# Attention and the last tile's chain in a new order on every engine, and two experts ranked early

## The chip, the cores and the metric

The kernel runs on eight NeuronCores of one Trainium2 chip, all eight at once, in one launch. Each core has a matrix engine (TensorE, PE in the rows), VectorE (DVE), ScalarE (ACT), GpSimd (POOL) and SyncE (SP), which here only starts transfers. The engines run their own instruction streams in order and meet at semaphores. The metric is the device time in microseconds of the slowest core; lower is better.

## What is computed

One transformer block with modulation: layer norm, causal attention with 16 heads of 8 columns and rotary positions, a gated residual, a second layer norm, and a mixture of 8 experts of which each takes the 128 tokens with the highest affinity (top k over the 512 tokens). Batch 4, 512 tokens, width 128, inner width 512, float32.

```
q, k, v = heads(h @ Wq.T), heads(h @ Wk.T), heads(h @ Wv.T)
q = q * cos + rotate_half(q) * sin          # k alike
scores = einsum('bhqd,bhkd->bhqk', q, k) * SCALE      # causal
out = einsum('bhqk,bhkd->bhqd', softmax(scores), v)
x = x + ga * (out @ Wo.T)
h = layernorm(x) * (1 + cb) + sb
affinity = softmax(einsum('bsd,ed->bse', h, gate_w)).transpose(0, 2, 1)
gating, idx = top_k(affinity, 128)           # per expert
x_in = h[bidx, idx]
y = (silu(x_in @ w_gate) * (x_in @ w_up)) @ w_down     # per expert
x = x + gb * zeros.at[bidx, idx].add(gating[..., None] * y)
```

## The kernel before

Two cores share one batch entry; both do all of its attention and each one half of the output columns of the experts. Everything stays on the core. There is no scheduler: the order on each engine is written out by hand, as a list of calls in the body of that engine, and the eight banks of PSUM are dealt out by a table (BANKS, L68), in which each use of a bank has its place. `when_free` makes an engine wait until the earlier uses of the bank are read, `when_full` until it is written, `when_read` until it has been read.

Attention is cut into eleven units (UNITS, L44): a unit is a tile of 128 query rows and one, two or four of the four sets of heads. Units 0 and 1 are tile 1 with two sets each, unit 2 is tile 0 with all four, units 3 to 6 are tile 2 (384 columns of keys), units 7 to 10 tile 3 (512 columns). Each unit uses the four row groups of TensorE at once, each with a bank of its own, so that a unit holds four of the eight banks. It goes through these steps:

- `first_scores` (L668): scores with the queries as rows (L645) and the causal mask added by small matmuls (L649), into four banks;
- `take_maxima` (VectorE, L1088): the maximum of each row, four reductions out of these banks;
- `turn_maxima` (L700): transposes of the maxima; `place_maxima` (VectorE, L1096) adds them into spare rows of the queries, so that the second product gives scores less their maximum;
- `second_scores` (L674, matmuls L663), transposed, into four other banks;
- `exponentiate` (ScalarE, L487) into SBUF; `mask_unit` (GpSimd, L360) zeroes the diagonal tile's upper half;
- `weigh` (L703, matmuls L722): the product with the values; the sum of the weights comes out in a column of its own. `copy_out` (ScalarE, L495) frees the bank.

The tiles are then finished in three groups: tiles 0 and 1, tile 2, tile 3. `finish` on TensorE issues the named steps of a group: heads (L753), normed (L758), project (L763), centred (L768), route (L773). Between them stand VectorE's `norm_output`, `add_residual`, `centre`, `take_logits` and `take_affinity`, ScalarE's copies and `soften`, and GpSimd's `invert` and `normalise`. Ahead of the last group's steps stand pairs of dummy matmuls (`finish_warm`, L604).

After the last affinity, experts are ranked: an expert's affinities are spread over the partitions by TensorE (L860), VectorE compares (`rank_tokens`, L1204, four instructions), TensorE counts (`count`, L885), and VectorE makes one-hot rows (`place_tokens`, L1222), with which TensorE gathers the tokens (L899). Then come the gate, up and down products of the expert (L927, L939, L953) and the scatter (L969), over eight experts. The weights of an expert (640 KB) are fetched once the mask of a unit is done.

## Time and profile before

| | before |
|---|---|
| median of three runs | 121.81 us (121.76 to 122.95) |
| the profiled execution | 122.47 us |
| its span on the slowest core (1) | 119.7 us |
| spans of the eight cores | 118.4 to 119.7 us |
| TensorE busy | 104.3 us (87%) |
| VectorE busy | 76.0 us (63%) |
| ScalarE busy | 53.2 us (44%) |
| GpSimd busy | 35.6 us (30%) |

The span is what the profiler saw between the first and the last instruction of a core; 2.77 us of the execution lie around it. In the chain that ended last TensorE has 72%, VectorE 15%, ScalarE 6%. Shares of busy time are averages over stages; a wait is to be read in its stage.

### The profile page before, as it was taken

The numbers are of one execution on the slowest core, as the hardware profiler recorded it, in microseconds if no ns is written. First come the engines' busy times: TensorE is split into PE (matmuls) and PEld (weight loads), VectorE is DVE, ScalarE is ACT, GpSimd is POOL, SyncE is SP. The second block draws the span as 40 slices with busy tenths as digits, with TensorE's granted clock in tenths as the row PEclk, the third lists the DMA queues.
The fourth block names the chain that finished last, engine by engine and source line by source line (L and its number), as shares of the span: only waits on it lengthen the run. The fifth ranks groups of instructions, "written<-read, shape, count | busy, mean of one in ns | idle before, by whom it ended". The sixth has DMA issues, their size and how long they took to land.

```text
span 119.7 us, 4145 instructions; the slowest of 8 cores (118.4 to 119.7 us)
## 1 busy us (share of the span) xinstructions
PE 104.3 (87%) x1686; PEld 83.5 (70%) x1686; DVE 76.0 (63%) x261; ACT 53.2 (44%) x122; POOL 35.6 (30%) x88
## 2 busy tenths in 40 slices
PE   0489989998999989899996754999999999999981
PEld 0358779776677568678883422479898998999960
DVE  5846499763775297597213443694988978879331
ACT  4533761660616543562987327114423333333320
POOL 6230496232093102204354446000023033033120
PEclk9999999999859999999999996569999999999999
DMA  3892000046206553634500000000000000000001
GB/s 98 140 257 75 0 5 5 3 149 173 121 5 214 158 140 151 227 83 165 198 5 5 0 0 0 0 0 5 0 3 5 0 0 5 0 0 5 0 0 47
DMA packets 2610, 7.34 MB, mean 61 GB/s; under 512 B 416, under 2 KB 928, under 8 KB 2592
## 3 DMA queue, kind: packets, MB, share of 16 engines
q1 hardware_dynamic: 2448, 7.07, 20.0%
q8 instruction: 13, 0.21, 0.7%
q14 instruction: 5, 0.04, 0.1%
q10 hardware_dynamic: 144, 0.01, 0.1%
HBM read 6.95 MB, written 0.13 MB: 59 GB/s over the span
## 4 chain that ended last, share of the span: by engine, by line
PE 72%; DVE 15%; ACT 6%; issue 4%; POOL 1%; DVEq 0%; ACTq 0%
PE bank L645 9%; PE bank L663 9%; PE bank L722 8%; PE bank L939 7%; PE bank L927 6%; PE bank L634 5%; PE bank L899 5%; DVE maxima L1088 4%; PE bank L649 4%; PE bank L604 3%; PE bank L953 3%; ACT probs L487 3%; PE bank L969 3%; PE bank L885 2%; DVE beats L1204 2%
## 5 line engine op out<-in xcount | busy, mean ns | idle before, releaser
L1088 DVE TENSOR_REDUCE maxima<-bank 128x1 f32<-128x384 f32 (+3 forms) x44 | 25.6, 636 | 9.4 <-PE bank L649 9.4
L487 ACT ACTIVATE probs<-bank 128x512 f32<-128x512 f32 (+1 forms) x44 | 21.0, 565 | 13.4 <-PE bank L663 13.4
L360 POOL TENSOR_SCALAR_AFFINE_SELECT probs<-probs 128x512 f32<-128x512 f32 x16 | 9.9, 635 | 32.5 <-ACT probs L487 32.5
L645 PE MATMUL bank<-k_sets,q_pairs 32*128 32x256 f32 (+3 forms) x128 | 17.1, 466 | 0.2
L1204 DVE SCALAR_TENSOR_TENSOR beats<-bank,affinity,later 128x512 bf16<-128x512 f32 (+3 forms) x32 | 15.7, 547 | 1.4 <-PE bank L860 1.4
L663 PE MATMUL bank<-q_pairs,k_sets 32*128 32x128 f32 x320 | 13.0, 285 | 1.3 <-DVE q_pairs L1096 0.7
L663 PEld LDWEIGHTS bank<-q_pairs,k_sets 32*128 32x128 f32 x320 | 10.8, 186 | 2.8 <-DVE q_pairs L1096 1.1
L722 PE MATMUL bank<-probs,v_sb 128*32 128x128 f32 x320 | 11.5, 290 | 0.9 <-ACT probs L487 0.9
L645 PEld LDWEIGHTS bank<-k_sets,q_pairs 32*128 32x128 f32 x128 | 8.5, 184 | 3.3 <-DVE maxima L1088 1.2
L577 ACT ACTIVATE x_exp<-bank,modulate 128x128 f32<-128x128 f32 x8 | 3.7, 457 | 16.0 <-PE bank L899 16.0
L432 POOL CAST y_parts<-y 128x64 bf16<-128x64 f32 x7 | 1.7, 236 | 30.2 <-DVE y L1250 30.2
L722 PEld LDWEIGHTS bank<-probs,v_sb 128*32 128x32 f32 x320 | 8.7, 115 | 2.1 <-issue 1.3
L927 PE MATMUL bank<-x_exp,weights 128*128 128x128 f32 x64 | 9.2, 287 | 0.0
L939 PE MATMUL bank<-x_exp,weights 128*128 128x128 f32 x64 | 9.1, 286 | 0.0
L649 PEld LDWEIGHTS bank<-bits_sb 32*128 32x128 bf16 x256 | 6.9, 94 | 3.1 <-issue 2.3
L939 PEld LDWEIGHTS bank<-x_exp,weights 128*128 128x128 f32 x64 | 7.8, 191 | 1.4 <-issue 1.4
L649 PE MATMUL bank<-bits_sb 32*128 32x64 bf16 (+3 forms) x256 | 8.4, 199 | 0.0
L1241 DVE TENSOR_TENSOR inner<-bank,silu 128x512 f32<-128x512 f32 (+1 forms) x9 | 5.7, 633 | 4.2 <-PE bank L939 4.1
L927 PEld LDWEIGHTS bank<-x_exp,weights 128*128 128x128 f32 x64 | 7.7, 191 | 0.5
L594 ACT ACTIVATE silu<-bank 128x512 f32<-128x512 f32 (+1 forms) x9 | 4.9, 550 | 6.8 <-PE bank L927 6.8
L604 PE MATMUL bank<-ident_b 128*128 128x512 bf16 x16 | 6.0, 475 | 2.0 <-DVE o_norm L1106 0.6
L899 PE MATMUL bank<-onehot,xn_parts 128*128 128x128 bf16 x96 | 7.1, 226 | 0.1
(140 smaller groups left out, 167.8 us busy)
## 6 DMA issues: line engine op xcount, KB each, us to landing
weights<-in_expert_w SPq DMA_DIRECT2D x8, 640.0 KB, 4.6
rope_sb<-in_rope SPq DMA_DIRECT2D x2, 256.0 KB, 6.5
x_sb<-in_x SPq DMA_DIRECT2D x1, 256.0 KB, 2.7
attn_sb<-in_attn_w SPq DMA_DIRECT2D x1, 256.0 KB, 5.3
wmod_sb<-in_wmod SPq DMA_DIRECT2D x1, 256.0 KB, 6.6
wmod_sb<-in_wmod SPq DMA_DIRECT2D x1, 128.0 KB, 2.9
attn_sb<-in_attn_w SPq DMA_DIRECT2D x1, 128.0 KB, 6.3
out_x<-result SPq DMA_DIRECT2D x1, 128.0 KB, 1.7
```

The costliest lines, as they stand in the source:

```text
L360: last = pool.affine_select(out=w, in_=w, compare_op=ALU.is_ge, fill=0.0, base=0, pattern=[[0, RT], [1, 128]], channel_multiplier=-1)
L487: act.activation(probs[:, u % 4, i, 0:width(u)], bank[:, bank_of("exp", u, i), 0:width(u)], ACT.Exp, scale=SCALE).then_inc(free[bank_of("e ...
L604: pe.matmul(bank[:, k, :], ident_b[:, :], ident_b[:, :].unsqueeze(1).to_broadcast([128, T, 128]), start=True, stop=True)
L645: last = pe.matmul(at[:, n, :], q_pairs[rt, j // 2, t * 128:(t + 1) * 128], k_sets[rt, j, 0:128 * (t + 1)], start=(n == 0), stop=False)
L649: last = pe.matmul(at[:, slot, 128 * t + 32 * c:128 * (t + 1)], shifted[rt, 96 - 32 * c:224 - 32 * c], causal[rt, 0:128 - 32 * c], start=F ...
L663: last = pe.matmul(at[:, slot, kt * 128:(kt + 1) * 128], k_sets[rt, j, kt * 128:(kt + 1) * 128], q_pairs[rt, j // 2, t * 128:(t + 1) * 128 ...
L722: last = pe.matmul(bank[rows(i), k, column:column + 128], v_sb[:, kt, SETS * i + j, :], probs[:, u % 4, i, at:at + 128], start=(u == WEIGH ...
L899: last = pe.matmul(bank[:, 2, 0:SLOTS], xn_parts[:, t, n, :], onehot[:, e % 2, t, :], start=(t == 0 and n == 0), stop=(t == T - 1 and n == ...
L927: last = pe.matmul(tiles_of(to)[:, k, :], weights[:, e, k * 128:(k + 1) * 128], x_exp[:, e % 2, :], start=True, stop=True)
L939: last = pe.matmul(tiles_of(to)[:, k, :], weights[:, e, INNER + k * 128:INNER + (k + 1) * 128], x_exp[:, e % 2, :], start=True, stop=True)
L1088: dve.tensor_reduce(to, scores, AX.X, ALU.max).then_inc(free[bank_of("max", u, i)], 1)
L1204: last = dve.scalar_tensor_tensor(out=beats[:, e % 2, t, 0:width], in0=bank[:, 0, t * 128:S], scalar=affinity[:, t, e:e + 1], in1=later[:, ...
```

## The change

All lists of calls are new, and so is the table of banks. What follows is what they do.

- **Maxima ahead.** `first_scores` and `take_maxima` of a unit run two to five units ahead of its `second_scores`. The order of first scores is now 0, 1, 2, 4, 5, 3, 6, 7, 10, 8, 9, that of second scores 0, 1, 2, 3, 4, 6, 5, 7, 8, 9, 10.
- **Masks over all sets at once.** In units with several sets one matmul per 32 rows covers all sets, with the causal pattern repeated by a stride of zero.
- **The start.** The late half of the queries is projected behind the first scores of unit 0, the values behind the second scores of unit 0. The gates are issued ahead of the second scores of unit 0.
- **The last tile.** The dummy matmuls stand behind the steps instead of ahead of them, in other numbers. The copy and turning of the residual's own half (`copy_own`, `turn_halves`, `copy_halves`) and ScalarE's table load move ahead of the ranking. `centre` centres before it takes the variance.
- **Experts 0 and 1 early.** Their affinities of tiles 0 to 2 are spread and compared before the last tile's affinity is there (`spread_early`, `rank_early`); then only the last tile is compared (`rank_rest`), in two instructions. What tokens of the last tile lose against earlier ones is counted by three more small matmuls (losers).
- **Gather.** It waits for each tile's one-hot rows instead of for all four, and the transposes of the split affinity (`turn_parts`) stand behind the gating sums and wait for the ranking of expert 1.

In the rows of the order, a row is an engine's instruction with its line, what it writes and reads, the size of one, and how many of them follow one another.

TensorE's start of attention before (h_t, attn_sb: the projections; k_sets, q_pairs: first scores; bits_sb: the masks; the last row is the values):

```order
L634 MATMUL bank<-h_t,attn_sb 128x256 x8
L645 MATMUL bank<-k_sets,q_pairs 128x256 x8
L649 MATMUL bank<-bits_sb 128x128 x4
L649 MATMUL bank<-bits_sb 128x96 x4
L649 MATMUL bank<-bits_sb 128x64 x4
L649 MATMUL bank<-bits_sb 128x32 x4
L649 MATMUL bank<-bits_sb 128x128 x4
L649 MATMUL bank<-bits_sb 128x96 x4
L649 MATMUL bank<-bits_sb 128x64 x4
L649 MATMUL bank<-bits_sb 128x32 x4
L687 MATMUL bank<-attn_sb,h_t 128x128 x4
```

And the same place now:

```order
L680 MATMUL bank<-h_t,attn_sb 128x256 x6
L700 MATMUL bank<-k_sets,q_pairs 128x256 x8
L704 MATMUL bank<-bits_sb 128x2x128 x4
L704 MATMUL bank<-bits_sb 128x2x96 x4
L704 MATMUL bank<-bits_sb 128x2x64 x4
L704 MATMUL bank<-bits_sb 128x2x32 x4
L680 MATMUL bank<-h_t,attn_sb 128x256 x2
```

Two projections moved behind unit 0, and its 32 mask instructions became 16 of twice the width.

TensorE around the gates before (probs, v_sb: a weighing; wmod_sb, sc: the gates; q_pairs first: second scores, here of unit 2):

```order
L722 MATMUL bank<-probs,v_sb 32x128 x16
L738 MATMUL bank<-wmod_sb,sc 128x128
L741 MATMUL bank<-sc,wmod_sb 64x1 x2
L613 MATMUL bank<-sc,wmod_sb 128x1 x2
L663 MATMUL bank<-q_pairs,k_sets 128x128 x16
```

And now, where the second scores are those of unit 0 (ident, maxima: transposes of maxima; attn_sb, h_t: the values):

```order
L755 MATMUL bank<-ident,maxima 128x128
L802 MATMUL bank<-wmod_sb,sc 128x128
L805 MATMUL bank<-sc,wmod_sb 64x1 x2
L660 MATMUL bank<-sc,wmod_sb 128x1 x2
L718 MATMUL bank<-q_pairs,k_sets 128x128 x16
L742 MATMUL bank<-attn_sb,h_t 128x128 x4
L755 MATMUL bank<-ident,maxima 128x128
```

The gates moved ahead by two units, and the values stand behind them.

VectorE from the last tile's centring to the ranking of expert 0 before (beats, beaten: comparisons and their sums):

```order
L1127 TENSOR_SCALAR x_centred<-x,moments 128x128
L1136 SCALAR_TENSOR_TENSOR logits<-bank,rstd,logit_shift 128x8
L1141 TENSOR_REDUCE soft<-logits 128x1
L1146 RECIPROCAL soft<-soft 128x1
L1148 TENSOR_TENSOR affinity<-soft 128x8
L1204 SCALAR_TENSOR_TENSOR beats,beaten<-bank,affinity,later 128x512
L1204 SCALAR_TENSOR_TENSOR beats,beaten<-bank,affinity,later 128x384
L1204 SCALAR_TENSOR_TENSOR beats,beaten<-bank,affinity,later 128x256
L1204 SCALAR_TENSOR_TENSOR beats,beaten<-bank,affinity,later 128x128
```

And now, from the early comparisons on:

```order
L1240 SCALAR_TENSOR_TENSOR beats,beaten<-bank,affinity,later 128x128
L1246 TENSOR_TENSOR fixed<-small_sb,beaten 128x3
L1215 SCALAR_TENSOR_TENSOR logits<-bank,rstd,logit_shift 128x8
L1220 TENSOR_REDUCE soft<-logits 128x1
L1240 SCALAR_TENSOR_TENSOR beats,beaten<-bank,affinity,later 128x384
L1240 SCALAR_TENSOR_TENSOR beats,beaten<-bank,affinity,later 128x256
L1225 RECIPROCAL soft<-soft 128x1
L1227 TENSOR_TENSOR affinity<-soft 128x8
L1240 SCALAR_TENSOR_TENSOR beats,beaten<-bank,affinity,later 128x128
L1246 TENSOR_TENSOR fixed<-small_sb,beaten 128x3
L1253 TENSOR_SCALAR losers,below<-bank,affinity 128x384
L1256 SCALAR_TENSOR_TENSOR beats,beaten<-bank,affinity,later 128x128
```

The comparisons of 512 columns are gone for experts 0 and 1; three of 384, 256 and 128 columns stand ahead of the last logits, two between the last logits and the last affinity.

The core of the diff:

```diff
-    max:0:0=5 max:0:1=6 max:0:2=3 max:0:3=4 v:0=7 max:1:0=1 max:1:1=5 max:1:2=0
+    k_turned:1=3 max:0:0=5 max:0:1=6 max:0:2=0 max:0:3=4 q_turned:1=1 q:1=3 max:1:0=5
...
                 else:
-                    slot, c = divmod(n - steps, RT)
-                    last = pe.matmul(at[:, slot, 128 * t + 32 * c:128 * (t + 1)],
-                                     shifted[rt, 96 - 32 * c:224 - 32 * c], causal[rt, 0:128 - 32 * c],
-                                     start=False, stop=(n == 5 * steps - 1))
+                    c = n - steps
+                    last = pe.matmul(at[:, :, 128 * t + 32 * c:128 * (t + 1)], shifted[rt, 96 - 32 * c:224 - 32 * c],
+                                     causal[rt, 0:128 - 32 * c].unsqueeze(1).to_broadcast([ROWS, steps, 128 - 32 * c]),
+                                     start=False, stop=(c == RT - 1))
...
+            def spread_early(e):
+
+                k = SPREAD_IN[e]
+                when_free(pe, "spread", e)
+                pe.wait_ge(aff_ready, 2)
+                for t in range(T - 1):
+                    last = pe.transpose(tiles_of(k)[:, t, :], affinity[:, t, e:e + 1].to_broadcast([128, 128]), ident[:, :])
+                last.then_inc(early_spread, 1)
...
             first_scores(0)
-            project_values()
+            project(1, 1, "q_turned")
+            project(1, 0, "q")
             pe.wait_ge(k_ready, 4)
             pe.wait_ge(q_ready, 2)
             first_scores(1)
+            first_scores(2)
             turn_maxima(0, 0)
-            first_scores(2)
+            finish("gates", 0)
             second_scores(0, 0)
+            project_values()
             turn_maxima(1, 1)
             pe.wait_ge(late_keys, 4)
             pe.wait_ge(late_queries, 2)
-            first_scores(3)
+            first_scores(4)
             second_scores(1, 1)
             turn_maxima(2, 2)
-            first_scores(4)
+            first_scores(5)
             weigh(0, (0,))
-            finish("gates", 0)
+            first_scores(3)
             second_scores(2, 2)
-            first_scores(5)
+            first_scores(6)
...
             finish("heads", 1)
             weigh(5, (7,))
-            second_scores(9, 6)
+            finish("normed", 1)
+            second_scores(10, 6)
+            finish("project", 1)
             weigh(5, (8,))
-            finish("normed", 1)
-            finish("route", 0)
-            second_scores(10, 6)
             weigh(6, (9,))
-            finish("project", 1)
+            finish("centred", 1)
             weigh(6, (10,))
-            finish_warm(2, "heads", 2)
-            finish("centred", 1)
-            finish_warm(2, "normed", 2)
             finish("route", 1)
-            finish_warm(2, "project", 2)
-            finish_warm(2, "centred", 2)
-            finish_warm(2, "route", 2)
...
+            finish("heads", 2)
+            keep_warm(2)
+            finish("normed", 2)
+            keep_warm(1)
+            finish("project", 2)
+            spread_early(0)
+            spread_early(1)
+            finish("centred", 2)
+            keep_warm(1)
+            finish("route", 2)
+            turn_halves()
+            keep_warm(3)
...
+            def rank_early(e, t):
+
+                if t == 0:
+                    dve.wait_ge(early_spread, e + 1)
+                    dve.wait_ge(consts, 4)
+                width = S - 128 - t * 128
+                last = dve.scalar_tensor_tensor(out=beats[:, e % 2, t, 0:width], in0=bank[:, SPREAD_IN[e], t * 128:S - 128],
+                                                scalar=affinity[:, t, e:e + 1], in1=later[:, 0:width],
+                                                op0=ALU.is_le, op1=ALU.mult, accum_out=beaten[:, e, t:t + 1])
...
+            def rank_rest(e):
+
+                of = SPREAD_IN[e]
+                dve.wait_ge(aff_ready, 3)
+                dve.tensor_scalar(losers[:, e, :], bank[:, of, 0:S - 128], affinity[:, T - 1, e:e + 1], None,
+                                  ALU.is_lt, ALU.add, accum_out=below[:, e:e + 1]).then_inc(early_below, 1)
+                dve.wait_ge(aff_spread, e + 1)
+                dve.scalar_tensor_tensor(out=beats[:, e % 2, T - 1, 0:128], in0=bank[:, LAST_IN[e], 0:128],
+                                         scalar=affinity[:, T - 1, e:e + 1], in1=later[:, 0:128],
+                                         op0=ALU.is_le, op1=ALU.mult, accum_out=beaten[:, e, T - 1:T]).then_inc(beats_ready, 1)
```

## Rows read from the trace of the kernel before

**Rows 1.** Spans of the cores: span and mean granted TensorE clock.
```profile
core 0: 118.4 us, clock 0.986
core 1: 119.7 us, clock 0.957
```

**Rows 2.** Page, 40 slices: granted TensorE clock in tenths, one digit a slice.
```profile
PEclk9999999999859999999999996569999999999999
```

**Rows 3.** Chain of waits (start us, us, what): first scores of units 3 and 10.
```profile
21.48 0.96 PE bank L645 x3
...
23.26 0.89 PE bank L663 x24
...
51.70 0.93 PE bank L645 x4
...
53.66 1.45 PE bank L722 x48
```

**Rows 4.** Timeline of TensorE (start us, us, line): first scores of units 6 and 9.
```profile
36.28 0.83 PE L645 MATMUL bank<-k_sets,q_pairs 32*128 32x384 f32 x8
36.93 0.32 PE L649 MATMUL bank<-bits_sb 32*128 32x128 bf16 x16
...
48.17 1.14 PE L645 MATMUL bank<-k_sets,q_pairs 32*128 32x512 f32 x8
49.13 0.32 PE L649 MATMUL bank<-bits_sb 32*128 32x128 bf16 x16
49.39 0.33 PE L700 MATMUL bank<-ident,maxima 128*128 128x128 f32 x1
```

**Rows 5.** The projections' line: shortest, median and longest instruction in ns.
```profile
L634 PE MATMUL bank<-h_t,attn_sb x16: 379/512/767, 8.0 to 13.0; 128*128 128x256 f32 x16
```

**Rows 6.** Timelines of VectorE and TensorE: paired queries and first scores.
```profile
12.72 0.62 DVE L1059 TENSOR_SCALAR q_pairs<-qk,small_sb 128x256 f32<-128x256 f32 x2
...
13.35 1.15 PE L645 MATMUL bank<-k_sets,q_pairs 32*128 32x256 f32 x16
```

**Rows 7.** Timeline of TensorE: in brackets the idle time before and its releaser.
```profile
17.57 0.30 PE L700 MATMUL bank<-ident,maxima 128*128 128x128 f32 x1 [0.32 <-DVE maxima L1088]
...
29.96 1.15 PE L663 MATMUL bank<-q_pairs,k_sets 32*128 32x128 f32 x26 [0.62 <-DVE gate_floor L1071]
...
64.17 1.13 PE L722 MATMUL bank<-probs,v_sb 128*32 128x128 f32 x32 [0.72 <-ACT probs L487]
```

**Rows 8.** Timeline of TensorE: masks of unit 2.
```profile
19.14 0.87 PE L649 MATMUL bank<-bits_sb 32*128 32x64 bf16 x57
```

**Rows 9.** Page, costliest groups: busy us, mean ns, idle before.
```profile
L1088 DVE TENSOR_REDUCE maxima<-bank 128x1 f32<-128x384 f32 (+3 forms) x44 | 25.6, 636 | 9.4 <-PE bank L649 9.4
```

**Rows 10.** Timeline of VectorE: a unit's reductions, the last affinity, a ranking.
```profile
37.29 1.95 DVE L1088 TENSOR_REDUCE maxima<-bank 128x1 f32<-128x384 f32 x4 [1.80 <-PE bank L649]
...
73.09 0.17 DVE L1148 TENSOR_TENSOR affinity<-soft 128x8 f32<-128x8 f32 x1
...
75.30 0.61 DVE L1204 SCALAR_TENSOR_TENSOR beats<-bank,affinity,later 128x384 bf16<-128x384 f32 x1
```

**Rows 11.** Chain of waits: the last tile, from its last copy to the first expert.
```profile
65.37 0.27 ACT o_raw L495
65.69 0.61 PE bank L604 x2
...
68.07 0.24 DVE logits L1136
...
69.31 0.21 DVE x L1113
...
71.25 0.60 PE bank L604 x2
...
78.21 0.75 DVE onehot L1222 x4
...
80.95 1.04 PE bank L927 x8
```

428 lines of the change are left out of this document (249 added, 179 removed).

## The prediction

> **What bounds the kernel now.** I read the spans of the cores first, then the page, then the chain of waits, then the timelines of TensorE, VectorE and ScalarE around the places where the chain changes engine. The profiled execution is core 1's, 119.7 us long; core 0 needs 118.4 [rows 1]. The page's clock line has two stretches at half of full speed (1.2 instead of 2.4 GHz): slices 10 and 11, about 32 to 35.8 us, and slices 24 to 26, about 73 to 79.4 [rows 2]. Core 0 has only a short one of the second kind. Three stages matter. Attention runs from 13.35 us (first scores) to 65.37 (copy of the last output), 52.0 us [rows 6, 11]. The chain of the last tile runs from there to the first expert's gate matmul at 80.95, 15.6 us [rows 11]. The experts take the rest, 38.75 us; the change leaves their loop alone but for its first count and gather, so I carry the 38.75 over.
>
> In attention TensorE also looks busy throughout, but that is partly an illusion: a row-tiled matmul that waits for its bank counts as busy between its neighbours. The proof is that equal work takes unequal time. Unit 6 (one set, 384 wide) needs 0.97 us from its first score matmul to its last mask, unit 9 (512 wide) 1.28, of which the first 0.1 overlaps the work before: 1.2 [rows 4]. Unit 3, the same work as 6, takes from 21.48 to 23.26, and unit 10, the same as 9, from 51.70 to 53.66 [rows 3]. In between, single late matmuls sit among the masks: one of the four banks was still being read. VectorE at that moment reduces the unit before (four reductions of 384 columns take 1.95 us [rows 10], longer than the 0.97 of TensorE for the same unit). Six of the eight late units (3, 4, 5, 7, 8, 10) show such an excess, from 0.81 at the first to 0.76 at the last [rows 3], in sum **4.9 us**.
>
> **Attention, term by term.** The change computes the maxima of a unit two to five units before its exponentials, so that a bank's reader has more time, and deals out the banks anew.
>
> (a) The hidden waits: minus 4.9.
>
> (b) The gates. TensorE now issues them just before the second scores of unit 2, which then wait for VectorE's five gate steps: 0.62 us idle before the matmuls at 29.96 [rows 7], after about half a microsecond in which only a few of them got started. Afterwards they stand before the second scores of unit 0, which use other banks, and VectorE takes them only after unit 2's reductions. Minus 1.0. The gate steps, about as long as that idle time, then delay the placing of unit 1's maxima; the values' projection, moved to this place, covers most of it.
>
> (c) The early half-clock stretch follows that idle time on cores 1 and 7 alone. The worth of being without it is what separates core 1 from core 0: minus 1.3 [rows 1, 2].
>
> (d) Named waits in the rest of attention: three of a third of a microsecond for maxima, the first 0.32, and 0.72 before the last weighing for the exponentials of unit 10 [rows 7]. The second scores of unit 10 now go ahead of the weighing of units 8 and 9 (about 1.1 us each), which covers the four exponentials. I take minus 1.4 of the 1.7.
>
> (e) Masks. Units 0, 1 and 2 issued 32, 32 and 64 mask instructions; with all sets in one they issue 16 each, with the same columns. The rows give 0.87 us for 57 [rows 8], 15 ns each. If the count sets the time, 80 fewer save 1.2; if the columns do, nothing. By columns the 1280 of unit 2 at 2.4 GHz need 0.53 us, and 640 need 0.27, so I take minus 0.6, between both.
>
> (f) The start. Two of eight projections (late queries; two instructions each, of 0.38 us at full rate [rows 5]) move behind the first scores, plus 1.5; the first scores then wait only for the paired queries, the first of which is ready at about 13.03 (half of the 0.62 from 12.72), minus 0.3 [rows 6]. Plus 1.2 in all. By my estimate TensorE is idle there from about 12.0 to 13.05, when its first six projections are done.
>
> (g) New waits. I walked the new order with the durations above. The scores of unit 5 come 1.3 us of TensorE work after those of unit 4, whose reductions take 1.95 [rows 10]: 0.5. The scores of unit 6 want banks of unit 3, which VectorE reaches only after unit 5: 0.5. The second scores of unit 0 lose 0.3, four other places 0.2 to 0.3 each. Plus 2.2. The lower bound is nothing, the upper the 4.9 of (a) once more.
>
> Sum: 4.9 + 1.0 + 1.3 + 1.4 + 0.6 - 1.2 - 2.2 = **5.8 us less**. ScalarE stays ahead in that walk: its last exponentials are ready about 0.3 us before TensorE comes to weigh them. If that cover were gone, they would set the end, and the 0.72 of (d) came back.
>
> The new order has 40 stretches of one tile shape (scores, weighing, whole array) between first scores and last weighing, against 37. The rows show no price for it: the whole-array transpose at 49.39 starts before the last mask of 49.13 is over [rows 4]. The Trainium skill, TensorEngine Tiling (Array Packing), Key Properties, says that a change of tiling mode drains TensorE. By that rule the new order pays three more drains; by the row it pays nothing, and the sum stands on the row.
>
> **The last tile's chain.** The last weighing ends near 65.2, and the routing matmul of the last tile near 72.0, behind the warm-up pair at 71.25 [rows 11]: 6.8 us. Three pairs of warm-up matmuls stand on that way, each ahead of the step that all wait for, the first 0.61 and the last 0.60 us; and VectorE takes the tile before from its logits (68.07) to its affinity before it turns to the last residual (69.31), 1.2 us [rows 11]. Now the warm-ups stand behind the steps, and the logits and affinity of the earlier tiles fall into waits: minus 1.8 and minus 1.2, of which I give 0.4 back, since ScalarE now takes other copies first. So 4.2 to the routing. But VectorE ranks experts 0 and 1 in the gaps. Three early instructions for expert 0 have twice the columns of the 384 wide ranking (0.61 [rows 10]), so 1.2, and a fix of 0.1; they begin 0.1 after the centring and hold back the last logits by 0.6. Two for expert 1 hold back the last affinity by 0.5. Logits, exponential and affinity need 1.4. The last affinity is thus ready 4.2 + 0.6 + 1.4 + 0.5 = 6.7 after the weighing instead of 8.1 (73.09 and its 0.17 [rows 10]): minus 1.4.
>
> From there to the last one-hot (78.96) it took 5.7 us [rows 11]: four transposes, four rankings, a count, all at half clock. Now: the leftover early instruction and its fix 0.6, the losers' comparison, 128 columns of ranking 0.4, count 0.3, rank 0.2, one-hots 0.8 (0.75 [rows 11]). The losers' comparison (384 columns out of PSUM with a sum) is not in the trace. It lies between a reduction of that width (1.95 over 4, 0.49) and the ranking of that width (0.61) [rows 10]; I take 0.55. Together 2.85: minus 2.85. The six early transposes run while VectorE is on the statistics.
>
> From the last one-hot to the gate matmul (80.95) it took 2.0 us [rows 11]. The gather now starts per tile, but the parts' transposes, which stand ahead of the gate matmul, wait for expert 1's ranking (0.95 after the last one-hot). With them 1.5: minus 0.5. Silu's table load leaves this stretch; it lies beside the ranking.
>
> Sum: **4.7 us less**.
>
> **The total.** 5.8 + 4.7 = 10.5. For semaphore steps that my walk doesn't hold, and for half-clock stretches in a last-tile chain where TensorE still idles, I take back 0.8: 9.7 us. The profiled execution took 122.47 us (span 119.7, 2.77 around it), so 112.8; it stood 0.66 above the median of 121.81. Against the median I predict **112.1, rounded 112.0 us**.
>
> **The rivals.** First: VectorE becomes what attention waits for. The 44 reductions are busy for 25.6 us [rows 9]; with placing, gates, the first norm, residual and centring it has about 31 us to do before its last reduction, where the new order leaves 36. For it speaks that every bank of a score unit is freed by this queue; against it that the maxima run ahead: at each placing I walked, TensorE comes half a microsecond or more after it. If the 4.9 come back: 112.0 + 4.9 = 116.9. Chance 0.18. The Trainium skill, TensorEngine Tiling (Array Packing), PSUM Bottleneck, has this as a rule: after a fourfold gain by tiling, the copy out of PSUM may become the bottleneck. The trace of before agrees at the six late units; that the new order escapes it, no run here shows yet.
>
> Second: the clock. TensorE idles for a microsecond while it has just come to full rate (the projections' instructions go from 0.77 us down to 0.38 [rows 5]), and again in the last-tile chain. The early half-clock stretch of this trace came after 1.1 us of little work at the gates [rows 2, 7]. Two such stretches more, one of them reaching into the experts, cost half of their length each, 1.7 us for 3.4: 115.4. Chance 0.08.
>
> Third: the change doesn't do what it says. If the 1.9 us units are simply that dear, (a) and (g) both fall away: 4.9 - 2.2 = 2.7 more, 114.7. Units 6 and 9 speak against it. Chance 0.04.
>
> Fourth, the other side: scores and reductions run one after the other. If a unit's scores wait for all reductions of the unit before, and the placing for those of a unit still to come, each unit loses its four reductions, 1.95 us at 384 columns and about a quarter more at 512. Slower than before needs five of eleven units so, beyond the forecast; at seven it is 112 + 7 x 2.2 = 127.4. For it speaks that placings stand behind whole units' reductions in the new order; against it that the bank table gives no unit all four banks of its predecessor. Chance 0.03.
>
> Fifth, better: neither the 2.2 of (g) nor the 0.8 taken back: 109.0. Chance 0.07.
>
> **How the numbers follow.** The forecast keeps 0.60, with a range of its own from 109.5 to 114.5. The range 109.0 to 116.5 leaves out about half of the first rival, the fourth, and a little below. A measurement of this kernel tells about 1% from no change. All cases but the fourth are faster by more than that: faster 0.95, same 0.02, slower 0.03.
>
> **What would show it.** The score units of 384 columns take about 1 us and those of 512 about 1.25, wherever they stand; the last output is copied near 59 us; no half clock between 30 and 36; from the last weighing to the last affinity about 6.8 us, on to the last one-hot 2.9, on to the gate matmul 1.5; about 38.8 from there to the end. I am wrong if units still take 1.9, if VectorE's reductions stand back to back while TensorE waits, or if the experts' loop starts at half clock.

## The result and the profile after

The changed kernel takes 117.64 us against 122.22 in the same set (four runs each): ratio 0.9617, interval 0.9545 to 0.969. It is faster by 4.6 us, where 9.8 were forecast. A second set gave 117.54, ratio 0.9596 (0.9502 to 0.9689). Runs come in a faster and a slower state; here and below a median is of all runs of a set and a ratio of those in the faster state alone, so the two need not agree to the last tenth.

Spans and mean granted clock of three cores of the changed kernel, the counterpart of [rows 1], and the clock line of its page, of [rows 2]:

```profile
core 0: 113.1 us, clock 0.967
core 1: 115.8 us, clock 0.954
core 5: 114.3 us, clock 0.982
```

```profile
PEclk9999999999999999999995997559999999999999
```

The early half-clock stretch is gone; a new one stands in slice 21 and the late one is still there. The profiled execution took 117.59 us, 1.8 around the span of core 1.

Attention went much as walked. The timeline of TensorE, core 1: the masks of units 0 and 2 (these two answer [rows 8]), the first and last row of units 3, 6 and 10, and the scores of unit 9 (of [rows 3, 4]):

```profile
14.43 0.48 PE L704 MATMUL bank<-bits_sb 32*128 32x256 bf16 x16
...
18.46 0.70 PE L704 MATMUL bank<-bits_sb 32*128 32x384 bf16 x13
...
28.47 1.09 PE L700 MATMUL bank<-k_sets,q_pairs 32*128 32x384 f32 x8
...
29.44 0.26 PE L704 MATMUL bank<-bits_sb 32*128 32x96 bf16 x9
...
30.78 1.09 PE L700 MATMUL bank<-k_sets,q_pairs 32*128 32x384 f32 x5
...
31.72 0.61 PE L704 MATMUL bank<-bits_sb 32*128 32x32 bf16 x10
...
36.80 1.24 PE L700 MATMUL bank<-k_sets,q_pairs 32*128 32x512 f32 x8
...
37.93 0.25 PE L704 MATMUL bank<-bits_sb 32*128 32x96 bf16 x6
...
45.90 1.07 PE L700 MATMUL bank<-k_sets,q_pairs 32*128 32x512 f32 x8
```

Unit 3 takes 1.23 us from first row to end of last instead of 1.78, unit 10 1.38 instead of 1.96. Unit 6, which had no hidden wait, now has one: 1.55 from the row at 30.78, and its first matmul had started at 30.40 already, among the second scores of unit 2. Over the eight late units some 2.1 us of excess are left of 4.9. No row in this stretch waits for the gates any more.

Then TensorE stands still. The timeline at units 8, 9 and 10, first core 1, then (from 56.39) core 4:

```profile
57.03 1.28 PE L777 MATMUL bank<-probs,v_sb 128*32 128x128 f32 x35
60.33 1.52 PE L777 MATMUL bank<-probs,v_sb 128*32 128x128 f32 x29 [2.02 <-issue]
61.78 0.48 PE L832 MATMUL bank<-ident,x_centred 128*128 128x128 f32 x1
62.19 1.94 PE L777 MATMUL bank<-probs,v_sb 128*32 128x128 f32 x32
...
56.39 2.45 PE L777 MATMUL bank<-probs,v_sb 128*32 128x128 f32 x64
58.77 0.33 PE L832 MATMUL bank<-ident,x_centred 128*128 128x128 f32 x1
59.03 1.08 PE L777 MATMUL bank<-probs,v_sb 128*32 128x128 f32 x32
```

Core 1 waits 2.02 us in the middle of the products, for nothing that a semaphore shows ("issue"), and the next weighing runs at half clock, 1.94 us instead of 1.08. Stretches of core 1 (busy time of TensorE, its weight load, VectorE, ScalarE and GpSimd, then granted clock, DMA share, GB/s):

```profile
58.00:60.00 2.00, 0.30 (x7) 0.04 (x3) 0.35 (x2) 1.53 (x7) 1.26 (x4) 1.00 0.02 3
60.00:62.00 2.00, 1.68 (x30) 1.23 (x29) 0.00 (x0) 0.00 (x0) 0.00 (x0) 0.70 0.03 8
62.00:64.00 2.00, 2.00 (x33) 1.39 (x32) 0.00 (x0) 0.27 (x1) 0.00 (x0) 0.50 0.00 0
```

Core 5, which stands still longest (2.32 us), keeps its clock there. Cores 0 and 4 show no such gap, though core 4 takes 2.45 us for the 64 products that take 1.95 on core 0 of e5_both below; the other six stand still for 0.4 to 2.3 us. From the first scores to the end of the last weighing it takes 47.3 us on cores 0 and 4, 50.6 on core 1.

The last tile's part of the chain of waits of core 1, for [rows 11]:

```profile
62.26 1.87 PE bank L777 x32
...
69.82 0.22 DVE logits L1215
...
71.29 0.18 DVE affinity L1227
...
73.60 0.30 DVE onehot L1339
...
74.04 1.44 PE bank L977 x12
...
76.52 1.75 PE bank L1007 x8
```

From the end of the weighing at 64.13 it is 7.3 us to the last affinity and 12.3 to the gate product. Gather and gate product take 1.44 and 1.82 in the timeline, where the same instructions need 0.83 and 1.16 at full clock. On six of the eight cores the stretch at half clock lies almost wholly over the experts: it is 6.8 us long and begins at most 0.5 us ahead of the first gate product. Three stretches of core 0, columns as above:

```profile
72.00:74.00 2.00, 2.00 (x18) 1.94 (x18) 0.00 (x0) 0.57 (x2) 0.00 (x0) 0.50 0.04 8
74.00:76.00 2.00, 2.00 (x13) 1.55 (x10) 0.97 (x6) 0.53 (x1) 0.00 (x0) 0.50 0.00 0
76.00:78.00 2.00, 2.00 (x19) 1.94 (x18) 1.21 (x2) 0.00 (x1) 0.00 (x0) 0.50 0.00 0
```

TensorE is busy throughout at 1.2 GHz. The experts (first gate product to the end of the span) take 41.3 us there, 39.1 and 39.35 on cores 5 and 1, instead of 38.75. On these six cores the clock falls 11.2 to 11.8 us after the last weighing; in the kernel before it fell after 5.9 to 10.0.

Two theories follow. **A**: the stall is a fetch of TensorE's instructions that comes late behind the loads of experts' weights. The view of DMA queues, in stretches of 0.2 us, shows the packets of 16 KB on queue 8 (instructions) that go with this place; middle of the stretch, and where TensorE resumes, in us:

```
core                 4     0     7     2     6     3     1     5
changed: packet   54.7  55.5  56.3  56.7  56.9  57.1  57.9  58.1
         resumes     -     - 59.11 59.03 59.17 59.40 60.33 60.57
e1_spaced         52.7  53.5  53.5  54.1  55.1  53.3  53.5  53.5
e2_crowded        54.3  55.1  55.3  55.7  56.5  56.5  57.9  56.1
e13_one_load      56.3  56.5  56.1  55.7  54.7  55.3  55.7  56.1
```

In the changed kernel TensorE resumes 2.3 to 2.8 us behind its packet, and cores with an early packet don't stall. **B**: the clock halves because TensorE has waited so much in the last tile's chain; the chain is 4 us shorter now and the fall comes later in it, so the stretch lands on the experts, which are TensorE's own time. Rivals: the stream is simply used up too fast, whatever the loads do; the clock doesn't care what the waits hold; something else in attention or chain is longer.

### The profile page after: what moved, and what is told of

Its sections match the earlier page's. It is cut to its first block, busy times and chain, and to the rows that moved or that the text cites. A ratio compares the mean times of both kernels' runs of the same rounds, so it can differ in the third digit from the quotient of the medians.

```text
span 115.8 us, 3974 instructions; the slowest of 8 cores (113.0 to 115.8 us)
## 1 busy us (share of the span) xinstructions
PE 101.3 (88%) x1600; PEld 81.4 (70%) x1600; DVE 77.0 (66%) x267; ACT 53.4 (46%) x122; POOL 35.6 (31%) x90
## 4 chain that ended last, share of the span: by engine, by line
PE 77%; DVE 13%; issue 6%; ACT 1%; POOL 1%; DVEq 0%; ACTq 0%
PE bank L700 10%; PE bank L718 10%; PE bank L777 9%; PE bank L1007 7%; PE bank L1019 7%; PE bank L977 5%; PE bank L680 4%; PE bank L1033 3%; PE bank L704 3%; PE bank L1049 3%; DVE beats L1240 2%; DVE beats L1315 2%; PE bank L938 2%; PE bank L755 2%; DVE maxima L1167 2%
## 5 line engine op out<-in xcount | busy, mean ns | idle before, releaser
L516 ACT ACTIVATE probs<-bank 128x512 f32<-128x512 f32 (+1 forms) x44 | 21.3, 563 | 11.5 <-PE bank L718 11.5
L389 POOL TENSOR_SCALAR_AFFINE_SELECT probs<-probs 128x512 f32<-128x512 f32 x15 | 9.3, 635 | 19.9 <-ACT probs L516 19.3
L777 PE MATMUL bank<-probs,v_sb 128*32 128x128 f32 x320 | 12.5, 297 | 2.0 <-issue 2.0
L700 PE MATMUL bank<-k_sets,q_pairs 32*128 32x256 f32 (+3 forms) x128 | 14.0, 461 | 0.3
L1315 DVE SCALAR_TENSOR_TENSOR beats<-bank,affinity,later 128x512 bf16<-128x512 f32 (+3 forms) x24 | 11.7, 545 | 0.0
L1007 PE MATMUL bank<-x_exp,weights 128*128 128x128 f32 x64 | 9.9, 302 | 0.0
L1019 PE MATMUL bank<-x_exp,weights 128*128 128x128 f32 x64 | 9.1, 286 | 0.0
L1007 PEld LDWEIGHTS bank<-x_exp,weights 128*128 128x128 f32 x64 | 8.4, 205 | 0.7 <-issue 0.2
L700 PEld LDWEIGHTS bank<-k_sets,q_pairs 32*128 32x128 f32 x128 | 6.9, 184 | 2.8 <-issue 1.5
L1019 PEld LDWEIGHTS bank<-x_exp,weights 128*128 128x128 f32 x64 | 7.7, 191 | 1.4 <-issue 1.4
L704 PEld LDWEIGHTS bank<-bits_sb 32*128 32x128 bf16 x176 | 5.4, 93 | 3.0 <-issue 2.3
L977 PEld LDWEIGHTS bank<-onehot,xn_parts 128*128 128x128 bf16 x96 | 6.5, 104 | 0.8 <-POOL xn_parts L417 0.7
L680 PE MATMUL bank<-h_t,attn_sb 128*128 128x256 f32 x16 | 6.4, 572 | 0.2 <-ACT h_t L486 0.2
```

Source lines behind the costliest of these rows:

```text
L389: last = pool.affine_select(out=w, in_=w, compare_op=ALU.is_ge, fill=0.0, base=0, pattern=[[0, RT], [1, 128]], channel_multiplier=-1)
L516: act.activation(probs[:, u % 4, i, 0:width(u)], bank[:, bank_of("exp", u, i), 0:width(u)], ACT.Exp, scale=SCALE).then_inc(free[bank_of("e ...
L680: pe.matmul(bank[:, bank_of(name, half), 0:S // 2], attn_sb[:, m, :], h_t[:, HALVES[half]], start=True, stop=True).then_inc(full[bank_of(n ...
L700: last = pe.matmul(at[:, n, :], q_pairs[rt, j // 2, t * 128:(t + 1) * 128], k_sets[rt, j, 0:128 * (t + 1)], start=(n == 0), stop=False)
L704: last = pe.matmul(at[:, :, 128 * t + 32 * c:128 * (t + 1)], shifted[rt, 96 - 32 * c:224 - 32 * c], causal[rt, 0:128 - 32 * c].unsqueeze(1 ...
L777: last = pe.matmul(bank[rows(i), k, column:column + 128], v_sb[:, kt, SETS * i + j, :], probs[:, u % 4, i, at:at + 128], start=(u == WEIGH ...
```

## The experiments

**A and B apart and together.** e1_spaced moves two loads:

```diff
-                sp.wait_ge(masked, e + 1)
+                if e < 6:
+                    sp.wait_ge(masked, e + 1)
+                elif e == 6:
+                    sp.wait_ge(masked, N_UNITS)
+                else:
+                    sp.wait_ge(gate_full, 1)
```

> The last two loads of experts' weights wait longer: the one of expert 6 for the last mask (about 62 us), the one of expert 7 for the first product of expert 0 (about 77 us); nothing else changes. Theory A: the 2.0 us in which TensorE stands still after 35 of the 64 products of the eighth and ninth units (core 1, 58.3 us; 0 on cores 0 and 4, 1.0 to 2.3 on the others) is a fetch of TensorE's instructions that comes late behind the two 640 KB loads that the faster attention now starts 2 us apart at 50 and 52 us. Then no core stands still there, the fetch (queue 8) comes at about 54.7 us on every core as on core 4, and weigh(10) ends near 60.2 us on every core; the time falls by 1 to 3 us, to 114.6 to 116.6. Rival: TensorE has simply used up its instructions faster than they can be fetched; then the stall stays, 1 to 2.3 us on six cores, and the time stays at 117.6 within 0.5.

It takes 116.14 us, ratio 0.9473 (0.9412 to 0.9533): 1.5 less. No core stands still, packets come at 52.7 to 55.1, attention takes 46.8 us on five cores and 47.3 on three. The half-clock stretches stay on seven cores. So theory A holds in so far as the loads bring about the stall.

e2_crowded starts the loads of experts 5, 6 and 7 together:

```diff
-                sp.wait_ge(masked, e + 1)
+                sp.wait_ge(masked, e + 1 if e < 5 else 8)
```

> The suspected collision is made bigger: the loads of experts 5, 6 and 7 all start at the ninth unit's predecessor's mask (about 52 us), three 640 KB transfers one behind another, some 13 us. Theory A (the fetch of TensorE's instructions waits behind the loads): the fetch that came at 54.7 to 58.1 us comes later still or takes longer, the stall inside the products of units 8 and 9 grows to 3 to 6 us and is there on all eight cores, and the time rises to 119 to 122. Rival (the stream is used up faster than it can be fetched, whatever the loads do): stall 0 to 2.3 us as before, time 117.6 within 0.5.

It takes 117.06 us, ratio 0.9488 (0.9403 to 0.9572): against my expectation it is no slower than the changed kernel, and by the ratio it is as quick as e1_spaced. Core 3, timeline and stretches (columns as above):

```profile
57.06 1.28 PE L777 MATMUL bank<-probs,v_sb 128*32 128x128 f32 x35
59.63 1.07 PE L777 MATMUL bank<-probs,v_sb 128*32 128x128 f32 x29 [1.30 <-issue]
```

```profile
56.00:58.00 2.00, 2.00 (x64) 1.71 (x58) 0.77 (x3) 1.62 (x4) 0.99 (x3) 1.00 0.99 198
58.00:60.00 2.00, 0.70 (x26) 0.44 (x22) 0.35 (x3) 1.56 (x7) 1.30 (x4) 1.00 0.85 274
```

The DMA engines are full, yet the packets come no later than in the changed kernel, and three cores stall at this place, for 0.2 to 1.3 us (one of them also twice before, for 0.38 and 0.32). So a packet doesn't wait until the queued loads are through: that part of theory A falls. The Trainium skill, DMA: Bandwidth & Descriptors, Queues, rings and completion order, says that a DMA engine takes turns between its queues packet by packet; this run fits that, with a packet at 57.9 at the latest with three loads queued against 58.1 with two. How a load delays the packet all the same stays open.

e3_warm fills the waits with more products whose result nobody reads (`keep_warm` and `warm_up` issue that many, of 512 columns each):

```diff
             finish("heads", 2)
-            keep_warm(2)
+            keep_warm(3)
             finish("normed", 2)
-            keep_warm(1)
+            keep_warm(2)
...
             spread_early(1)
+            keep_warm(3)
             finish("centred", 2)
-            keep_warm(1)
+            keep_warm(2)
             finish("route", 2)
             turn_halves()
-            keep_warm(3)
+            keep_warm(9)
...
-            warm_up(2, 3)
+            warm_up(3, 3)
             count(0)
+            warm_up(4, 3)
             gather(0)
```

> 17 more 512-column products without use in the waits of the last tile's chain and between the counts and the gathering of expert 0 (some 3.6 us of TensorE work in some 4 us of waits); nothing else changes. Theory B: the granted clock halves (on seven cores for 6.8 us from 70.5 to 73 us on) because TensorE has waited so much between 64 and 71 us, and the stretch now lies on the gathering and the first products of expert 0, which are TensorE's own time. With the waits filled, the cores stay at full clock up to the last expert, the stretch from the last one-hot of expert 0 to the end falls from 41.4 to 38.5 to 39.5 us, and the time falls by 1.5 to 3 us, to 114.5 to 116. Rival: the clock falls after a long busy stretch whatever the waits hold; then the half-clock stretch stays where it is and the time stays within 0.5 of 117.6, or rises by up to 1 where products without use delay the chain.

It takes 114.62 us, ratio 0.9362 (0.9291 to 0.9433): 3.0 less. The clock stays at 0.997 to 1.0 on all cores, the chain takes 11.5 us on each, the experts 38.7. The stall of 0.4 to 0.95 us is still on every core. Theory B holds.

e4_cold takes the nine such products out:

```diff
-            keep_warm(2)
+            keep_warm(0)
             finish("normed", 2)
-            keep_warm(1)
+            keep_warm(0)
...
             finish("centred", 2)
-            keep_warm(1)
+            keep_warm(0)
             finish("route", 2)
             turn_halves()
-            keep_warm(3)
+            keep_warm(0)
...
-            warm_up(2, 3)
+            warm_up(0, 3)
```

> All nine products without use behind the last tile's chain are taken out (2, 1, 1, 3 and 2); nothing else changes. Theory B: with more waiting the clock halves earlier in the chain, on all cores, from 66 to 71 us on; where the stretch still reaches into the first expert it costs as much as now, where it ends before, up to 2 us less; no core stays at full clock; time 116 to 119. Rival: the fall has nothing to do with what TensorE does in the waits; stretches at 70.5 to 73 us as before, time 117.6 within 0.5.

It takes 118.02 us, ratio 0.962 (0.9557 to 0.9684), the same as with them. Every core of every run has a mean clock of 0.924 to 0.955; on core 0 of the profile the clock is halved from 64.4 to 74.6 us. As theory B says, the fall comes earlier, 2.4 to 5.6 us after the last weighing. The stretch is longer, 10.2 to 17.1 us, so it still reaches into the first expert (experts 39.0 to 42.3 us).

e5_both is e1_spaced and e3_warm in one.

> The two edits together: the last two loads of experts' weights moved behind the attention (e1_spaced) and the 17 more products without use in the last tile's chain (e3_warm). Theories A and B as the two parts of what the prediction missed: no stall at the eighth and ninth units (0.4 to 0.95 us with the fuller chain alone), full clock on all cores, every core's span 109.5 to 111.5 against 110.0 in the predicted sum, time 112.3 to 113.5. Rival C: a third part is missing, attention or the last tile's chain longer than the walk; then spans stay over 111.5 at full clock and without a stall, time 113.5 to 114.6.

It takes 113.21 us, ratio 0.9255 (0.9207 to 0.9303). Two cores' spans, the shortest and the longest:

```profile
core 0: 109.8 us, clock 0.998
...
core 6: 111.2 us, clock 0.998
```

Seven spans of 109.8 to 110.5 are what the prediction summed up to (110.0). Core 6 still stands still once, for 0.44 us ahead of 53.80, behind a load that this edit leaves in place (DMA share 0.91 from 51 to 52 us). The longest span of each run is 110.9 to 112.1, and the time, which goes by the slowest core, stays 1.2 above the forecast. The two causes add up (medians in us):

```
                          loads as changed   last two loads late
products as changed            117.64              116.14
17 products more               114.62              113.21
```

**How little is needed.** e12_warm_late leaves out the six added products that stand ahead of the last logits:

```diff
-            keep_warm(3)
+            keep_warm(2)
             finish("normed", 2)
-            keep_warm(2)
+            keep_warm(1)
...
-            keep_warm(3)
             finish("centred", 2)
-            keep_warm(2)
+            keep_warm(1)
```

> On top of e5_both: of the 17 added products without use the six that stand ahead of the last logits are taken out again, the eleven behind the route product, between the spreading and the count, and ahead of the gathering stay. If the clock is decided by what TensorE does right before the experts, all cores stay at full clock, time 113.2 within 0.4. If the waits from 60 to 66 us count as well, half-clock stretches come back on some cores and the time is 114.2 to 116.

It takes 112.60 us, ratio 0.9197 (0.9162 to 0.9232), with spans of 109.8 to 110.6 us. The page's clock line:

```profile
PEclk9999999999999999999999999999999999999999
```

So filling the waits right before the experts is enough. This is the fastest kernel that leaves nothing out. Once more in another set:

> The mended kernel (last two loads of weights late, eleven more products without use behind the last route product) once more on the same chip: 112.6 within 0.5, full clock on all cores until the last expert.

It takes 112.92 us, ratio 0.9187 (0.9117 to 0.9257). Beside it ran the changed kernel:

> The changed kernel once more, beside the others on one chip: 117.6 within 0.5; half-clock stretches of 3.4 or 6.8 us over the start of the experts on most cores, a stall of up to 2.3 us in the products of units 8 and 9 on some.

It takes 117.54 us, with stalls of 0.38 to 2.05 us on all eight cores.

e13_one_load lets expert 6's load start with the eighth mask, on top of e5_both:

```diff
-                    sp.wait_ge(masked, N_UNITS)
+                    sp.wait_ge(masked, 8)
```

> On top of e5_both: the load of expert 6 starts with the eighth mask (about 51.5 us) again, that of expert 7 stays late, so one 640 KB load is under way, and none queued behind it, when TensorE's next instructions are fetched (52.7 to 54.7 us in e5_both where read). If one load under way is enough to delay the fetch: fetch at 54.5 to 57.5 us, a stall of 0.3 to 1.5 us among the products of units 8 and 9 on several cores, time 113.8 to 114.8. If it takes a queue of loads: fetch as in e5_both, no stall, time 113.2 within 0.4.

It takes 113.16 us, ratio 0.9235 (0.9209 to 0.9262): no loss, as the second case says. But the packets come at 54.7 to 56.5, as the first case says, and three cores stall a little (0.2 to 0.5 us). Core 7:

```profile
58.40 1.07 PE L782 MATMUL bank<-probs,v_sb 128*32 128x128 f32 x29 [0.50 <-issue]
```

Attention is 0.0 to 1.1 us longer than 46.8. One load under way thus delays the packet by 2 us (mean 55.8 against 53.65 in e1_spaced), as much as three queued (55.9 in e2_crowded), and most of it is covered. In the changed kernel the packet comes another 0.8 later (56.65), and that is no longer covered; these runs don't show why it is later there.

**Does the filling help any kernel?** b_warm puts 19 such products into the chain of the kernel before:

```diff
             finish("centred", 1)
+            warm_up(2, 5)
...
             finish("route", 1)
+            warm_up(1, 5)
             finish_warm(2, "project", 2)
+            warm_up(2, 5)
             finish_warm(2, "centred", 2)
+            warm_up(2, 5)
             finish_warm(2, "route", 2)
+            warm_up(6, 5)
...
             spread_affinity(0)
+            warm_up(4, 3)
...
             spread_affinity(1)
+            warm_up(2, 3)
             gather(0)
```

> The kernel before, with 19 more products without use in the waits of its last tile's chain (2, 1, 2, 2 and 6 behind the steps up to the last route product, 4 behind the first spreading, 2 ahead of the first gathering). If the half-clock stretch matters because the change moved it from waits onto TensorE's own work, it is worth little here: the chain of the cores whose stretch is 6.8 us long is 0.65 to 0.75 us longer in the trace than that of the cores with 3.4, the early stretch of 1.45 us on two cores stays, and the time falls by 0.3 to 1.3 us, to 121.0 to 122.2. If filling the waits is worth the same anywhere, it falls by 2.5 to 3.5, to 119 to 120.

It takes 120.85 us, ratio 0.9845 (0.9769 to 0.9921): 1.7 less, beyond my range for the first case and well short of the second. Its chain takes 13.87 us on all cores, instead of 14.9 to 15.7. So by these medians 1.7 of the 3.0 us were to be had before, and the change made the stretch dearer by 1.3; the ratio's interval allows 1.0 to 2.8 for the first of these.

**Terms of the prediction**, each on top of e5_both. e6_masks issues the masks of units 0 to 2 set by set, as before:

```diff
-                    last = pe.matmul(at[:, :, 128 * t + 32 * c:128 * (t + 1)], shifted[rt, 96 - 32 * c:224 - 32 * c],
+                    slot, c = divmod(n - steps, RT)
+                    last = pe.matmul(at[:, slot, 128 * t + 32 * c:128 * (t + 1)], shifted[rt, 96 - 32 * c:224 - 32 * c],
```

> On top of e5_both: masks of units 0, 1 and 2 set by set again, 32, 32 and 64 instructions instead of 16 each, with the same columns in all. The prediction's term (e) says plus 0.6 us, by the count of instructions plus 1.2, by the columns nothing; the trace of the changed kernel (16 masks of unit 0 in 0.48 us, 32 of before in 0.47) speaks for nothing, within 0.2.

It takes 114.38 us, ratio 0.935 (0.9317 to 0.9383): 1.2 more. Core 1 at unit 2's masks:

```profile
17.75 0.85 PE L709 MATMUL bank<-bits_sb 32*128 32x64 bf16 x56
19.20 0.17 PE L709 MATMUL bank<-bits_sb 32*128 32x32 bf16 x1 [0.60 <-issue]
```

From first scores to second scores of unit 0 it takes 7.3 us on core 5, which has no such stall, and 7.5 to 7.9 on the others, against 6.84: 0.46 for the instructions, up to 0.6 for a stall. Attention as a whole is 0.2 us longer on core 5 and 0.5 to 0.8 on the others but core 6, whose clock halves and which loses 1.9. On the slowest core (4) the rest of the 1.2 is the last transfer, of the result: from its issue to the end of the span it takes 3.4 us instead of 2.2, which says nothing of the masks. The DMA share at the stall is 0.00: this one comes without any load under way, 2.7 us behind its packet. So the rival of theory A is right as well: a quick run of short instructions can use up the stream by itself.

e7_gates puts the gates back ahead of unit 2's second scores, and VectorE takes them behind unit 5's maxima:

```diff
-            finish("gates", 0)
             second_scores(0, 0)
...
             first_scores(3)
+            finish("gates", 0)
             second_scores(2, 2)
```

> On top of e5_both: the matmuls of the gates stand just before the second scores of unit 2 again, and VectorE takes the gates after unit 5's maxima, as in the kernel before. Terms (b) and (c) of the prediction: TensorE waits about 1 us more before the second scores of unit 2, plus 1.0 us on every core, and 1.3 more on a core whose clock then halves near 32 us; time 1.0 to 1.5 above e5_both. Rival: the wait is covered because the scores of unit 6 and the weighing are there to be done, or it only moves what TensorE waits for later; plus 0.3 or less.

It takes 117.42 us, ratio 0.9529 (0.944 to 0.9617): 4.2 more by the medians, 3.4 by the ratios. Core 0 at this place, and three spans:

```profile
28.98 0.49 PE L807 MATMUL bank<-wmod_sb,sc 128*128 128x128 f32 x2
29.40 0.28 PE L810 MATMUL bank<-sc,wmod_sb 128*64 128x1 f32 x4
29.61 0.60 PE L665 MATMUL bank<-sc,wmod_sb 128*128 128x1 f32 x4
...
31.26 1.04 PE L723 MATMUL bank<-q_pairs,k_sets 32*128 32x128 f32 x25 [0.62 <-DVE gate_floor L1157]
```

```profile
core 0: 112.1 us, clock 1.000
core 1: 113.4 us, clock 0.985
core 2: 115.4 us, clock 0.967
```

The 0.62 of [rows 7] is back to the digit. Attention takes 49.1 us on the two cores that keep the clock: plus 2.35, for beside the 0.62 and the half microsecond in which few scores got started, the gates' own matmuls (1.2 us from 28.98 to the scores) stand on the path; ahead of unit 0's second scores they cost 0.07 (6.84 with them, 6.77 without). Three cores with the short early half-clock stretch need 50.25, three with the long one 51.85.

e9_half_max halves what each reduction reads, so that its result leaves half of the scores out:

```diff
+                    scores = scores[:, :, :, 0:64] if len(sets) == SETS else scores[:, :, 0:64 * (t + 1)]
                     dve.tensor_reduce(to, scores, AX.X, ALU.max).then_inc(free[bank_of("max", u, i)], 1)
```

> On top of e5_both: each of the 44 reductions reads half of its columns (its result is then no maximum of all scores; nothing else is left out), so VectorE has about 10 us less to do in attention. If VectorE's pace holds TensorE up in attention by the 2.2 us of term (g), the last weighing ends about 2.2 us earlier and the time falls by 2; if by the 4.9 of the first rival, by 4 to 5. If the maxima run far enough ahead, the last weighing moves by less than 0.7 us, and the time by as much.

It takes 111.52 us, ratio 0.9112 (0.9067 to 0.9157): 1.7 less. Attention takes 45.6 us, 1.15 less. So VectorE holds TensorE up a little, and doesn't set the pace.

e8_order, e11_late and e14_logits (this one on top of e12_warm_late) move the early ranking in VectorE's order. e8_order, in which TensorE also turns the parts behind gate(0):

```diff
             rank_early(0, 1)
-            rank_early(0, 2)
             take_logits(2)
-            rank_early(1, 0)
-            rank_early(1, 1)
+            rank_early(0, 2)
             take_affinity(2)
-            rank_early(1, 2)
...
             place_tokens(0)
+            rank_early(1, 0)
+            rank_early(1, 1)
+            rank_early(1, 2)
             rank_rest(1)
```

> On top of e5_both, the last tile's chain in another order: VectorE takes the last logits before the third early ranking of expert 0, and ranks expert 1 only behind expert 0's one-hots; TensorE turns the parts behind the first gate product instead of ahead of it. The walk of the prediction says that the early ranking holds the last logits up by 0.6 and the last affinity by 0.5 us; in the trace of the changed kernel's successor these holds are some 0.4 and 0.45. If they are on the path: last affinity 6.4 to 6.7 us after the last weighing instead of 7.3, gate product 0.7 to 1.2 us earlier than the 11.5 of e5_both, time 112.1 to 112.7. Rival: what expert 1's ranking does not do before, it must do behind, and the first counts or the second product of expert 0 then wait for it; time 113.0 to 113.6.

It takes 113.25 us, ratio 0.9261 (0.922 to 0.9303): the same. On core 1 the affinity comes 6.8 us after the weighing instead of 7.3 and the gate product 11.05 instead of 11.5, but the experts take 39.75 instead of 38.7. Core 1:

```profile
73.02 0.37 PE L944 MATMUL bank<-aff_rows,own_parts 24*128 24x512 bf16 x1 [0.42 <-ACT aff_rows L639]
```

The first gate product now waits for ScalarE (0.34), and this spread for the parts that were turned late. The rival was right.

e11_late, with all six behind the affinity:

```diff
+            take_logits(2)
+            take_affinity(2)
             rank_early(0, 0)
...
-            take_logits(2)
...
-            take_affinity(2)
```

> On top of e5_both: the six early rankings of experts 0 and 1 stand behind the last affinity in VectorE's order instead of in the waits ahead of it; the work is the same. By the durations of the trace, 1.75 us of ranking and 0.4 of fixing for expert 0, 1.6 and 0.2 for expert 1, less some 0.85 by which the last affinity comes earlier: the first gate product 2.5 to 3.1 us later, time 115.7 to 116.4 if the clock stays whole. Rival: the ranking ahead of the affinity only fills what the chain would wait anyway and was not on the path behind it; then the time stays within 0.5 of 113.2.

It takes 115.88 us, ratio 0.9444 (0.9408 to 0.9479): 2.7 more. At full clock the chain takes 13.07 us instead of 11.51, with the halved clock, back on three cores, 13.8 to 14.6. Core 1, the count:

```profile
70.47 0.18 PE L966 MATMUL bank<-ones_b,beats 128*128 128x1 bf16 x1 [2.02 <-DVE beats L1263]
```

Ranking early is worth 1.6 us by itself, less than the 2.5 to 3.1 expected: the affinity comes 0.7 earlier, about as expected, but from there to the last one-hot only 2.3 us are added (5.2 instead of 2.9), since part of the ranking had stood there anyway. The clock falls on three cores shortly behind those 2.02 us of waiting; core 1, which waits as long, keeps it.

e14_logits, with one ranking moved:

```diff
-            rank_early(0, 2)
             take_logits(2)
+            rank_early(0, 2)
             rank_early(1, 0)
```

> On top of e12_warm_late: VectorE takes the last logits ahead of the third early ranking of expert 0 and its fix. The trace shows the logits' product ready some 0.35 to 0.4 us before VectorE comes to it. If that hold is on the path, the last affinity and the first gate product come 0.3 to 0.4 us earlier (chain 11.15 instead of 11.5) and the time falls by as much, to 112.2. Rival: the ranking put off stands between the logits and the affinity, where ScalarE's exponential takes about 0.45 us, and three rankings (1.5 us) are more than that wait; then the affinity does not move and the time stays at 112.6 within 0.2.

It takes 113.00 us, ratio 0.9196 (0.9124 to 0.9269), against 112.92: the same. The affinity comes 0.4 later on core 1 and the gate product 0.2 (chain 11.71). The rival was right.

## Why the prediction was wrong, point by point

The sum had a span of 110.0 and 2.77 around it. Around it there were 1.8. The span was 115.8: 5.8 more. e5_both shows both causes, since without them most spans are 110 again. That they meet the sum so closely is partly luck: attention came out 0.3 longer than summed and the chain 0.5 to 0.65, which the 0.8 taken back happens to cover, and inside attention terms missed both ways.

**The step that failed** is the total: "for half-clock stretches in a last-tile chain where TensorE still idles, I take back 0.8", and with it "I carry the 38.75 over". The second rival names the mechanism ("one of them reaching into the experts") but prices it at 1.7 for each stretch and gives it 0.08. It cost 2.6 us in the experts on six cores and 0.8 in the chain on some (12.3 against 11.5), and with the waits filled 3.0 us of the time came back (e3_warm). What was overlooked stands in [rows 11] and [rows 2]: the stretch of before lay in the chain; with a chain 4 us shorter, work that follows moves under it. That the fall also came later in the chain than before had no term either; why it did, no run isolates. Also, 1.7 of the 15.55 of before were half clock (b_warm), so the new order alone takes 13.87 to 11.51, 2.4 less, where "**4.7 us less**" booked the clock's share as saved.

**Not foreseen**: the stall of TensorE beside the loads, 1.4 to 1.5 us of the time (e1_spaced; e3_warm against e5_both). The prediction says nothing of the loads: it never asked what the faster attention starts earlier, and beside what.

**Attention**: from first scores to last weighing the sum had 51.95 - 4.9 - 1.0 - 1.3 - 1.4 - 0.6 + 1.5 + 2.2 = 46.45; measured without the stall 46.8. Term by term:
- (a) hidden waits: 4.9 booked, 2.8 gone, 2.1 left; 1.0 of these the prediction has in (g), for units 5 and 6, where they are (0.55 and 0.58). Also, unit 5's part of the 4.9 holds some half clock that (c) books again: 2.10 us on core 1 against 1.52 on core 0, which kept its clock there. The kernel before, TensorE, core 1 (31.22, 32.22) and core 0:

```profile
31.22 1.19 PE L645 MATMUL bank<-k_sets,q_pairs 32*128 32x384 f32 x6
...
32.22 1.10 PE L649 MATMUL bank<-bits_sb 32*128 32x32 bf16 x10
...
32.00 1.06 PE L645 MATMUL bank<-k_sets,q_pairs 32*128 32x384 f32 x6
...
32.90 0.62 PE L649 MATMUL bank<-bits_sb 32*128 32x32 bf16 x10
```

- (b) gates: 1.0 booked; in the new order 2.35 (e7_gates), and on six cores the clock besides.
- (c) 1.3; the cores of before with and without that stretch differ by 1.45 (51.97 and 50.52).
- (d) the named waits are gone; not measured apart.
- (e) masks: 0.6 booked; 0.46, or up to 1.0 with the stall. What I expected before e6_masks ("nothing", from the rows of unit 0) was wrong, since it passed over unit 2.
- (f) the first scores start at 13.49 on core 1, at 12.85 to 13.4 elsewhere, instead of 13.05.
- (g) 2.2; the reductions' length carries 1.15 (e9_half_max). How the rest is shared between (a), (d), (f) and (g) stays open. The first rival (VectorE, 116.9) came near the time and was not the reason.

**The chain**: 10.85 forecast (15.55 less 4.7; its own parts, 6.7, 2.85 and 1.5, add up to 11.05), 11.51 measured at full clock. To the routing "4.2" became 5.3; that these are semaphore steps between engines is likely, not shown. The holds of logits and affinity (0.6 and 0.5) are smaller, the affinity 7.3 instead of 6.7; from there to the last one-hot 2.9, as forecast (the losers' comparison 0.60, sized 0.55); to the gate product 1.3 instead of 1.5.

**The checks it named**: 384-column units "about 1 us" came at 1.2 to 1.55, 512 at 1.2 to 1.4; no half clock from 30 to 36, right; last output "near 59": between 60.1 (end of the weighing) and 60.6 on core 4, between 64.1 and 64.6 on core 1; and "if the experts' loop starts at half clock" I am wrong: so it was.

## What to carry to other kernels

Shortening a stage moves what follows under whatever was tied to that stage: ask which of TensorE's own work a half-clock stretch or a transfer will meet next, and price it there. Fill waits ahead of a TensorE-bound stage with products that hold nothing up; eleven were worth as much as seventeen here. Try bulk loads outside the stretches in which TensorE runs many short instructions (two moved loads were worth 1.5 us here), and look at the queue of instructions when it stops with no semaphore to wait for.

## What the runs showed of the hardware

TensorE's instructions come by DMA too, in packets of 16 KB (the changed kernel's page of the profile, queues: packets, MB, share):

```profile
q8 instruction: 13, 0.21, 0.8%
```

One comes each 3.6 to 8.4 us in attention on core 1. Where TensorE had stopped, it resumed 2.3 to 2.8 us behind one in the changed kernel, 3.1 on core 3 of e2_crowded and 3.3 on core 6 of e5_both. The Trainium skill, Runtime: NRT & Kernel Launch, Instruction fetch mechanics, says that the stream is fetched ahead in 16 KiB blocks and that crossing a block is mostly hidden. The block's size agrees; that it is hidden doesn't, in runs of instructions of 15 to 35 ns each: 0.2 to 2.3 us per stall with loads under way, and up to 0.6 without (e6_masks). That queue 8 is TensorE's, and that the stop is the fetch itself, is inferred from these times and from e1_spaced; no row names either.

A stretch of 6.8 us at half clock cost 2.6 us where it lay on the experts' products and 1.7 in the chain of before. Not every core takes it: in one run of the changed kernel two cores kept a clock of 0.997 and 1.0 and had spans of 109.8 and 110.6, six others 0.954 to 0.97 and 112.8 to 115.9. With the waits ahead of the experts filled (e3_warm, e5_both, e12_warm_late), no profile shows one there.
